# Idle matmuls laid into three gaps of TensorE in a hybrid attention and Mamba layer

## The chip, the cores and the metric

The kernel runs on one Trainium2 chip, on all 8 NeuronCores of its two dies (cores 0 to 3 and 4 to 7). Each core takes 2 of the 16 sequences and works alone; nothing is exchanged. The metric is the device time of one execution in microseconds, which is that of the slowest core. Lower is better.

## The reference

Four residual blocks act on `x` of shape (16, 256, 128), each on a layer-normed input:

```python
x = x + attention(layernorm(x), W_attn, W_proj)          # 16 heads of 8, 64 landmarks
x = x + spectral_ffn(layernorm(x), w_re, w_im, bias)     # ifft(fft(x) @ w).real + bias
x = x + mamba(layernorm(x), W_in, conv_w, conv_b, W_x, W_dt, b_dt, A_log, D, W_out)
x = x + spectral_ffn(layernorm(x), w_re, w_im, bias)

# attention: q_l, k_l = means of q and k over groups of 4 rows (the landmarks)
L = softmax(q @ k_l.T); N = softmax(q_l @ k.T)
P = iterative_inverse(softmax(q_l @ k_l.T))              # 6 steps of a matrix polynomial
y = (L @ (P @ (N @ v))) @ W_proj

# mamba: causal convolution of 4 taps, silu, 16 states for each of 256 channels
delta = softplus(u @ W_x[:, :64] @ W_dt + b_dt)
state_t = exp(delta_t * A) * state_{t-1} + delta_t * B_t * u_t
y_t = sum_n state_t[n] * C_t[n] + D * u_t
out = (y * silu(res)) @ W_out
```

## The kernel before

The two sequences of a core are two chains, `b = 0` and `b = 1`, that share every engine. Each chain has 256 rows of 128 channels, held as two tiles of 128 rows, and its own four banks of PSUM: `bank(b, k)` is bank `4 b + k`. Nothing is tiled further: every step works on a whole chain.

The order of the work is written out by hand. For each engine `ORDER` holds a list of words `step/b` or `step.k/b`, and the engine's program calls the function of each word in that order. Engines meet only through semaphores; every step begins with its waits, and an engine goes through its steps strictly in order. TensorE's list begins `xn/0 landmarks/0 xn/1 K/0`, and around the second Mamba norm it reads `f/1 delta/0 bc/0 norm/1 conv/1 res/1 x2T/1 b.0/0 duT/0 b.1/0 delta/1 bc/1`.

The steps that the text below speaks of, with the line of their instructions in the profile:

- `xn` (`turn_xn`, L403): transposes of the normalised rows, twice; it waits for VectorE's `a_xn`. The first x of a chain comes by DMA, VectorE takes its statistics, ScalarE and VectorE form the inverse deviation, and VectorE writes `a_xn`.
- `landmarks` (`landmarks_k_q`): projections of the pooled rows to landmarks (L411), which wait for VectorE's `xpool`; then those of all rows to k (L417) and q (L421).
- `delta` (L623) and `bc` (L632, L636): the projections of the Mamba input `u` to delta, B and C.
- `norm` (`turn_m`, L380): two transposes of the normalised Mamba input `m_xn`; ScalarE copies them into `xpT`, from which `conv` (L596, L599) convolves and `res` (L607) projects. `x2T` (L380 too) transposes the rows themselves.
- `b` (`pick_b`, L672) picks rows of B, `duT` (L644) transposes delta times u.

An idle matmul multiplies a tile `idle` of zeros (bf16, 128 columns of weights, 512 columns of data) into a bank that is free at that time. Nothing reads the result. The table `IDLE` holds how many of them stand ahead of which step, one number for each chain:

```python
            def keep_busy(dst, n):

                for _ in range(n):
                    pe.matmul(dst[:, :], idle[:, 0:P], idle[:, :], start=True, stop=True)
```

Before the change nine stand at the very start of TensorE's program (`"x"`) and one ahead of the first `xn`; all other entries are 0. In `turn_xn` and `turn_m` they are issued ahead of the wait for the normalised rows. In the profile they are L394.

Of the kernel before, what the change touches and what calls it, by code (L numbers as in the profile page):

```python
# [21 lines left out]
NITER = 6  # L22
# [8 lines left out]
C0 = 64  # L31
SLOTS = 4

IDLE = {"x": (9, 0), "xn": (1, 0), "K": (0, 0), "N": (0, 0), "Y0": (0, 0), "square": (0,) * 2 * NITER,
        "cube": (0,) * 2 * NITER, "proj": (0, 0), "norm": (0, 0), "conv": (0, 0),
        "delta": (0, 0), "b": (0, 0)}
SPARE = B - 1
POOL_UNITS = (range(NU), range(NU - 1))
# [123 lines left out]
def hybrid_layer_kernel(nc, x, W_attn, W_proj, W_in, conv_w, conv_b, W_x, W_dt, b_dt, A_log, D, W_out,  # L162
                        w_re, w_im, bias, tab, dft, xt, turned_w, wx_t, out):
    ctx = ExitStack()
    with ctx:
# [124 lines left out]
        def bank(b, k):  # L290
            return PS[:, 4 * b + k, :]
# [85 lines left out]
        def _(pe):  # L377
# [13 lines left out]
# [5 lines that stand above are left out]
            def turn_xn(b, _):  # L396
                if b == 0:
                    keep_busy(bank(1, 2), IDLE["xn"][b])
                pe.wait_ge(S["a_xn_ready"], b + 1)
# [6 lines left out]
            def landmarks(b):  # L406
                pe.wait_ge(I["qkv_in"], 16)

                pe.wait_ge(S["xpool_ready"], b + 1)
                for n in range(2):  # L410
                    mm = pe.matmul(bank(b, 2 + n)[:, 0:NL], wqkv[:, n * C:(n + 1) * C], xpool[b][:, :],  # L411
                                   start=True, stop=True)
                mm.then_inc(S["lm_ps"], 1)

            def k_rows(b):
                pe.wait_ge(S["a_xT_ready"], b + 1)
                pe.matmul(bank(b, 0)[:, 0:T], wqkv[:, C:2 * C], a_xT[b][:, :], start=True, stop=True  # L417
                          ).then_inc(S["k_ps"], 1)

            def q_rows(b):  # L420
                pe.matmul(bank(b, 1)[:, 0:T], wqkv[:, 0:C], a_xT[b][:, :], start=True, stop=True  # L421
                          ).then_inc(S["q_ps"], 1)
# [9 lines left out]
            def K_scores(b, _):  # L432
                pe.wait_ge(S["qz_ready"], b + 1)
                pe.wait_ge(S["klu_ready"], b + 1)
                keep_busy(bank(b, 2), IDLE["K"][b])
                pe.sem_inc(heads_go, 1)
# [6 lines left out]
            def N_scores(b, j):  # L443
# [4 lines left out]
                else:  # L448

                    pe.wait_ge(S["K_sub"], b + 1)  # L450
                keep_busy(bank(b, 2 * j), IDLE["N"][b])
                pe.sem_inc(heads_go, 1)
# [42 lines left out]
            def by_head(b, lhs, rhs, c0, done):  # L495

                order = [(s, 4 * s + p) for p in range(4) for s in range(2)]
                order += [(1 - s, 4 * s + p) for p in range(4) for s in range(2)]
                pe.sem_inc(heads_go, 1)
                for s, q in order:  # L500
                    h = slice(s * NL, (s + 1) * NL)
                    mm = pe.matmul(pairs(b)[h, q, c0:ZC], lhs[b][h, q, 0:NL], rhs[b][h, q, c0:ZC],  # L502
                                   start=True, stop=True)
                mm.then_inc(done, 1)

            def first_Y(b, _):

                keep_busy(bank(b, 2), IDLE["Y0"][b])
                if b == SPARE:
# [4 lines left out]
            def square(b, j):  # L514
                pe.wait_ge(E["Y_ready"][b], j + 1)
                keep_busy(bank(b, 2), IDLE["square"][NITER * b + j])
                by_head(b, Yz, Yz, 0, E["sq_ps"][b])

            def cube(b, j):
                pe.wait_ge(E["S_ready"][b], j + 1)  # L520
                keep_busy(bank(b, 2), IDLE["cube"][NITER * b + j])
                by_head(b, Sz, Sz, 0, E["cube_ps"][b])
# [230 lines left out]
                mm.then_inc(I["folds_ps"], 1)  # L753

            def landmarks_k_q(b, _):
                landmarks(b)
                k_rows(b)
                q_rows(b)

            pe.wait_ge(I["idle_ready"], 1)  # L760
            keep_busy(bank(1, 2), IDLE["x"][0])
            pe.wait_ge(I["ident_in"], 16)
            steps = {"xn": turn_xn, "landmarks": landmarks_k_q, "K": K_scores, "v": v_rows, "N": N_scores,
                     "NT": turn_N, "sums": column_sums, "N_values": N_values, "w": turn_w, "Y0": first_Y, "square": square, "cube":
                     cube, "L": L_scores, "LT": turn_L, "L_sums": L_sums, "L_values": L_values, "proj": project_y, "f":
# [642 lines left out]
```

## Time and profile before

| | us |
|---|---|
| median of 3 runs | 156.12 (155.84 to 157.53) |
| the profiled execution's own time | 157.8 |
| span of its slowest core (core 3) | 155.1 |
| what lies around that span (157.8 - 155.1) | 2.7 |
| spans of its 8 cores | 151.6 to 155.1 |
| busy on the page's core: TensorE, VectorE, ScalarE, GpSimd | 140.5, 126.5, 83.9, 61.4 |

The profiled execution is 1.7 us above the median. The page is taken from the slowest of the cores; spans and granted clocks of the others can be read too. The granted clock is the share of full speed that the chip lets TensorE have; here it is 1.00 or 0.50 of 2.4 GHz, and numbers between come from stretches in which it changed. At the very start the column reads 1.00 although the idle matmuls there are spaced at half speed: it shows no level before the first change.

### The profile page before, as it was taken

What the parts mean: (1) busy time and instruction counts of PE and PEld (TensorE: products, weight loads), DVE (VectorE), ACT (ScalarE), POOL (GpSimd) and SP (SyncE); (2) the same over time, 40 slices, a digit from 0 to 9 for tenths busy, and PEclk for the clock granted to TensorE, in tenths of its full rate; (3) what the DMA queues carried; (4) which work ended last, traced back from release to release, by engine and by line L of the source; (5) the groups of instructions that cost most, each with busy time, mean ns of one, the idle gap of its engine ahead of it and who ended that gap; (6) DMA issues with size and microseconds to landing.
All of it is one profiled execution on the core that took longest, in us unless ns stands there. A gap on an engine that the chain in (4) does not pass through costs nothing.

```text
span 154.9 us, 3689 instructions; the slowest of 8 cores (151.6 to 155.1 us)
## 1 busy us (share of the span) xinstructions
PE 140.5 (91%) x1484; PEld 101.9 (66%) x1484; DVE 126.5 (82%) x219; ACT 83.9 (54%) x203; POOL 61.4 (40%) x57
## 2 busy tenths in 40 slices
PE   6599999999999999999979786866999999999991
PEld 2288767777997988887767574535547546645781
DVE  0848997579777778668878789999999999999983
ACT  3334696313544551526388759999995798030011
POOL 8021309404367156101000000601999599896100
PEclk9959999999999999999999689999999999999999
DMA  5778300000000000000000180028345651000002
GB/s 106 157 186 145 69 2 4 4 2 4 0 4 4 4 0 4 4 4 0 4 0 0 22 225 31 0 61 246 92 82 61 120 129 34 0 0 0 0 0 68
DMA packets 8048, 7.28 MB, mean 47 GB/s; under 512 B 2496, under 2 KB 5728, under 8 KB 8032
## 3 DMA queue, kind: packets, MB, share of 16 engines
q1 hardware_dynamic: 7888, 6.99, 20.2%
q8 instruction: 11, 0.18, 0.5%
q10 hardware_dynamic: 144, 0.07, 0.2%
q14 instruction: 5, 0.04, 0.1%
HBM read 6.76 MB, written 0.29 MB: 46 GB/s over the span
## 4 chain that ended last, share of the span: by engine, by line
PE 70%; ACT 8%; DVE 7%; DMA 6%; issue 4%; POOL 3%; DVEq 0%; POOLq 0%
PE PS L502 18%; PE PS L691 14%; PE PS L657 5%; DMA c_ring<-c_dram 3%; POOL arena L1051 3%; PE PS L599 3%; PE PS L539 3%; PE PS L465 3%; PE PS L545 3%; PE PS L455 3%; PE PS L387 2%; ACT arena L943 2%; DMA xin<-in_L_attn_a_x 2%; PE PS L439 2%; PE PS L484 1%
## 5 line engine op out<-in xcount | busy, mean ns | idle before, releaser
L1051 POOL TENSOR_TENSOR arena<-arena,c_ring 128x1024 f32<-128x1024 f32 x15 | 35.0, 2360 | 36.9 <-DVE arena L1328 36.9
L1328 DVE TENSOR_TENSOR_SCAN arena<-arena,PS 128x1024 f32<-128x1024 f32 x16 | 35.9, 2276 | 0.1
L943 ACT ACTIVATE arena<-delta,negA 128x255 f32<-128x255 f32 x64 | 26.8, 494 | 9.7 <-DVE arena L1328 9.7
L502 PEld LDWEIGHTS PS<-work 64*64 64x64 f32 x832 | 27.3, 133 | 4.1 <-issue 3.4
L502 PE MATMUL PS<-work 64*64 64x72 f32 x832 | 29.3, 225 | 0.0
L691 PE MATMUL PS<-arena,tb 128*128 128x512 f32 x60 | 28.0, 599 | 0.9 <-POOL arena L1051 0.8
L1036 POOL TENSOR_TENSOR work<-work 128x576 f32<-128x576 f32 (+1 forms) x12 | 14.6, 1228 | 21.0 <-DVE work L1161 17.7
L691 PEld LDWEIGHTS PS<-arena,tb 128*128 128x128 f32 x60 | 10.8, 190 | 11.7 <-issue 8.5
L779 ACT ACTIVATE work<-work 128x576 f32<-128x576 f32 (+1 forms) x12 | 7.1, 605 | 11.2 <-DVE work L1169 11.2
L657 PE MATMUL PS<-arena 128*128 128x256 f32 x48 | 11.6, 385 | 1.4 <-DVE arena L1328 1.4
L787 ACT ACTIVATE chains<-mv,eps_c 128x2 f32<-128x2 f32 x8 | 2.4, 297 | 18.9 <-DVE mv L1072 18.9
L1312 DVE TENSOR_TENSOR PS<-PS,du 128x1024 f32<-128x1024 f32 x10 | 12.1, 1224 | 0.5
L657 PEld LDWEIGHTS PS<-arena 128*128 128x128 f32 x48 | 8.7, 190 | 4.7 <-issue 3.8
L1161 DVE SCALAR_TENSOR_TENSOR work<-work,PS 128x576 f32<-128x576 f32 x12 | 9.0, 751 | 2.8 <-PE PS L502 2.7
L1169 DVE SCALAR_TENSOR_TENSOR work<-PS,work 128x576 f32<-128x576 f32 x10 | 7.6, 756 | 2.3 <-POOL work L1036 1.3
L779 ACT ACTIVATE arena<-PS 128x512 f32<-128x512 f32 (+1 forms) x10 | 7.9, 789 | 0.5 <-PE PS L465 0.5
L779 ACT ACTIVATE arena<-tb,bT 128x128 f32<-128x128 f32 x24 | 7.6, 388 | 0.0
L856 ACT ACTIVATE arena<-arena 128x1024 f32<-128x1024 f32 x4 | 4.2, 1054 | 5.1 <-DVE arena L1192 5.1
L836 ACT ACTIVATE arena<-PS,nmaxN 128x256 f32<-128x256 f32 x16 | 6.3, 537 | 0.0
L1185 DVE TENSOR_REDUCE nmaxL<-PS 128x16 f32<-128x1024 f32 x4 | 4.9, 1225 | 1.4 <-PE PS L539 1.4
L1023 POOL TENSOR_TENSOR c_ring<-klu,tb 128x512 f32<-128x512 f32 x2 | 2.1, 1042 | 9.8 <-ACT klu L779 9.8
L672 PE MATMUL PS<-bcs,pick_s 128*128 128x256 bf16 x20 | 3.8, 274 | 1.8 <-DVE PS L1312 1.4
(184 smaller groups left out, 240.3 us busy)
## 6 DMA issues: line engine op xcount, KB each, us to landing
c_ring<-c_dram SPq DMA_DIRECT2D x16, 256.0 KB, 5.9
df<-in_dft SPq DMA_DIRECT2D x1, 320.0 KB, 3.1
xin<-in_L_attn_a_x SPq DMA_DIRECT2D x2, 128.0 KB, 3.2
win<-in_L_attn_b_W_in SPq DMA_DIRECT2D x1, 256.0 KB, 4.3
convw_b<-in_L_attn_b_conv_w SPq DMA_DIRECT2D x1, 256.0 KB, 5.1
xT<-in_xT SPq DMA_DIRECT2D x2, 128.0 KB, 3.6
out_x<-m_xn SPq DMA_DIRECT2D x2, 128.0 KB, 1.8
wqkv<-in_L_attn_a_W_attn SPq DMA_DIRECT2D x1, 192.0 KB, 4.1
```

The source lines that it names most:

```text
L502: mm = pe.matmul(pairs(b)[h, q, c0:ZC], lhs[b][h, q, 0:NL], rhs[b][h, q, c0:ZC], start=True, stop=True)
L657: mm = pe.matmul(banks(b, 2, 2)[:, d, :].rearrange("p (n t) -> p n t", t=T)[:, :, t * P:(t + 1) * P], duT[b][:, t, d * P:(d + 1) * P], dia ...
L691: mm = pe.matmul(bank(b, 0), ident, hc[b][:, k % 2, :, n, :], start=(k == 0 and n == 0), stop=(k == NU - 1 and n == NQ - 1))
L779: return act.activation(dst, src, ACT.Copy, scale=scale)
L836: ins = act.activation(EN[b][:, 4 * s + 2 * j + i, :], bank(b, 2 * j + s)[:, i * T:(i + 1) * T], ACT.Exp, bias=nmaxN[b][:, 4 * j + n:4 * j ...
L943: ins = act.activation(dA[b][:, k % 2, d, n, 1:T], delta[b][:, d, 1:T], ACT.Exp, scale=negA[:, d, NQ * k + n:NQ * k + n + 1])
L1036: pool.tensor_tensor(Gz[b][:, :, c0:ZC], Gz[b][:, :, c0:ZC], Sz[b][:, :, c0:ZC], ALU.subtract).then_inc(E["G_ready"][b], 1)
L1051: pool.tensor_tensor(hc[b][:, k % 2].rearrange("p d n t -> p d (n t)"), hst[b][:, k % 2].rearrange("p d n t -> p d (n t)"), c_ring[b][:, k ...
L1161: dve.scalar_tensor_tensor(out=Sz[b][:, :, :], in0=Yz[b][:, :, :], scalar=Y_IN_S, in1=pairs(b)[:, :, 0:ZC], op0=ALU.mult, op1=ALU.add).the ...
L1169: dve.scalar_tensor_tensor(out=Yz[b][:, :, :], in0=pairs(b)[:, :, 0:ZC], scalar=SS_IN_Y, in1=Gz[b][:, :, :], op0=ALU.mult, op1=ALU.add).th ...
L1312: dve.tensor_tensor(driven(b), bank(b, 1).rearrange("p (n t) -> p n t", t=T).unsqueeze(1) .broadcast_to([P, DT, NQ, T]), du[b][:, :, :].un ...
L1328: dve.tensor_tensor_scan(flat(hst[b][:, k % 2]), flat(dA[b][:, k % 2]), flat(driven(b)), 0.0, ALU.mult, ALU.add).then_inc(E["h_ready"][b], 1)
```

## The change

Three numbers of `IDLE` change, and one call of `keep_busy` is new. Ten idle matmuls in place of nine stand at the very start (eleven in a row with the one of `xn`); one stands ahead of the landmark projections of chain 0, in front of their waits; three stand ahead of the Mamba transposes of chain 1, in front of the wait for `m_xn`. The computation is the same.

```diff
-IDLE = {"x": (9, 0), "xn": (1, 0), "K": (0, 0), "N": (0, 0), "Y0": (0, 0), "square": (0,) * 2 * NITER,
-        "cube": (0,) * 2 * NITER, "proj": (0, 0), "norm": (0, 0), "conv": (0, 0),
+IDLE = {"x": (10, 0), "xn": (1, 0), "pool": (1, 0), "K": (0, 0), "N": (0, 0), "Y0": (0, 0), "square": (0,) * 2 * NITER,
+        "cube": (0,) * 2 * NITER, "proj": (0, 0), "norm": (0, 3), "conv": (0, 0),
         "delta": (0, 0), "b": (0, 0)}
...
             def landmarks_k_q(b, _):
+                if b == 0:
+                    keep_busy(bank(1, 2), IDLE["pool"][b])
                 landmarks(b)
                 k_rows(b)
                 q_rows(b)
```

On TensorE, at the start of its program (`idle` is the tile of zeros, `xpool` the pooled rows, `a_xT` the transposed ones):

```order
 L376 UNCONDITIONAL_BRANCH
-L394 MATMUL PS<-idle 128x512 x10
+L394 MATMUL PS<-idle 128x512 x11
 L403 MATMUL PS<-tb,a_xn 128x128 x4
+L394 MATMUL PS<-idle 128x512
 L411 MATMUL PS<-xpool,wqkv 128x64 x2
 L417 MATMUL PS<-a_xT,wqkv 128x256
```

Eleven now stand in a row where ten stood, and one is new between the transposes and the landmark projections.

On TensorE, at the second Mamba norm (`wbc` and `wx` are the weights of B and C, `m_xn` the normalised rows):

```order
 L632 MATMUL PS<-u,wbc 80x256 x2
 L636 MATMUL PS<-wx,u 128x16 x4
+L394 MATMUL PS<-idle 128x512 x3
 L380 MATMUL PS<-tb,m_xn 128x128 x2
 L596 MATMUL PS<-xpT,win 128x259
```

Three are new between the C projections of chain 0 and the transposes of chain 1; no other instruction moved.

## Rows read from the trace of the kernel before

**Rows 1.** The page: busy time by engine; TensorE's clock in 40 slices; shares of the last chain.

```profile
PE 140.5 (91%) x1484; PEld 101.9 (66%) x1484; DVE 126.5 (82%) x219; ACT 83.9 (54%) x203; POOL 61.4 (40%) x57
...
PEclk9959999999999999999999689999999999999999
...
PE 70%; ACT 8%; DVE 7%; DMA 6%; issue 4%; POOL 3%; DVEq 0%; POOLq 0%
```

**Rows 2.** List of cores: span and mean granted TensorE clock.

```profile
core 0: 153.1 us, clock 0.989
...
core 2: 154.9 us, clock 0.978
core 3: 155.1 us, clock 0.977
core 4: 153.2 us, clock 0.988
core 5: 151.6 us, clock 1.000
...
core 7: 152.1 us, clock 1.000
```

**Rows 3.** Core 3, stretches: length, PE busy (instructions), granted clock, DMA share, GB/s.

```profile
8.00:11.00 3.00, 3.00 (x11) 0.50 0.90 234
11.00:12.00 1.00, 1.00 (x16) 0.82 0.26 63
...
87.00:89.50 2.50, 2.50 (x7) 0.50 0.10 14
```

**Rows 4.** Core 3 in order of time, the start: start, length, engine, line; idle before.

```profile
1.19 3.96 PE L394 MATMUL PS<-idle 128*128 128x512 bf16 x10 [1.19 <-DVE one_c L1366]
...
3.73 0.15 PEld L394 LDWEIGHTS PS<-idle 128*128 128x128 bf16 x1 [0.28 <-issue]
...
4.15 0.15 PEld L394 LDWEIGHTS PS<-idle 128*128 128x128 bf16 x1 [0.28 <-issue]
...
6.21 0.66 PE L403 MATMUL PS<-tb,a_xn 128*128 128x128 f32 x4 [1.06 <-DVE a_xn L1092]
...
7.48 0.67 PE L411 MATMUL PS<-xpool,wqkv 128*128 128x64 f32 x4 [0.61 <-DVE xpool L1098]
```

**Rows 5.** Core 4, TensorE in order of time, the start.

```profile
1.19 4.45 PE L394 MATMUL PS<-idle 128*128 128x512 bf16 x10 [1.19 <-DVE one_c L1366]
6.31 0.66 PE L403 MATMUL PS<-tb,a_xn 128*128 128x128 f32 x4 [0.67 <-DVE a_xn L1092]
7.58 0.63 PE L411 MATMUL PS<-xpool,wqkv 128*128 128x64 f32 x4 [0.61 <-DVE xpool L1098]
```

**Rows 6.** Core 3, TensorE in order of time, the second Mamba transposes.

```profile
83.93 0.96 PE L636 MATMUL PS<-wx,u 128*128 128x16 f32 x8
85.68 0.44 PE L380 MATMUL PS<-tb,m_xn 128*128 128x128 f32 x2 [0.79 <-DVE m_xn L1092]
86.68 1.20 PE L596 MATMUL PS<-xpT,win 128*128 128x259 f32 x2 [0.56 <-ACT xpT L779]
```

**Rows 7.** Core 4, TensorE in order of time, from those transposes on.

```profile
84.14 0.44 PE L380 MATMUL PS<-tb,m_xn 128*128 128x128 f32 x2 [0.79 <-DVE m_xn L1092]
...
91.11 0.39 PE L672 MATMUL PS<-bcs,pick_s 128*128 128x256 bf16 x2 [0.98 <-DVE PS L1312]
91.99 1.62 PE L623 MATMUL PS<-u,wxdt 128*128 128x256 f32 x3 [0.49 <-DVE u L1270]
```

**Rows 8.** Core 7, TensorE in order of time, the same transposes.

```profile
84.08 0.44 PE L380 MATMUL PS<-tb,m_xn 128*128 128x128 f32 x2 [0.79 <-DVE m_xn L1092]
```

**Rows 9.** Core 0, TensorE in order of time, the same transposes.

```profile
83.87 0.44 PE L380 MATMUL PS<-tb,m_xn 128*128 128x128 f32 x2 [0.79 <-DVE m_xn L1092]
```

**Rows 10.** Core 4, stretches as in group 3, the late one.

```profile
92.00:95.00 3.00, 3.00 (x7) 0.50 0.35 136
```

**Rows 11.** Core 0, TensorE in order of time, the start.

```profile
5.74 0.95 PE L403 MATMUL PS<-tb,a_xn 128*128 128x128 f32 x4
```

## The prediction

> **What bounds the kernel now.** I read four views in this order: the page's busy shares and clock row, the list of cores, TensorE's instructions in order of time on several cores, and its granted clock in short stretches. The page shows TensorE busy for 91% of the span and 70% of the chain that ended last [rows 1], so whatever slows TensorE is mostly paid in full. Its clock row shows two dips, near slice 3 and near slice 23. The list of cores says that these dips are not the same everywhere [rows 2]: cores 5 and 7 ran at a clock of 1.000 and took 151.6 and 152.1 us, cores 0 and 4 ran at 0.989 and 0.988 and took 153.1 and 153.2, cores 2 and 3 at 0.978 and 0.977 took 154.9 and 155.1. The time of the kernel is that of its slowest core, so the subject of this change is how many low stretches the unluckiest core catches, not what an average core does.
>
> **Three low stretches and their prices.** First, an early one. On core 3 the granted clock is 0.50 from 8 to 11 us, the lower of its two levels (1.2 of 2.4 GHz), and on its way back in the microsecond after [rows 3]. Before it the ten idle matmuls were over at 5.15, TensorE idled 1.06 us until the first transposes and 0.61 us until the landmark projections, 1.67 in sum [rows 4]. Core 4 idled 0.67 and 0.61, 1.28 in sum, and shows no early fall [rows 5]. From the landmark projections to the second Mamba transposes core 3 needs 85.68 - 7.48 = 78.20 us, core 4 84.14 - 7.58 = 76.56 [rows 4 to 7]: the early stretch costs 1.64 us, all of it carried on.
>
> Second, one at the second Mamba transposes. On core 3 the clock is 0.50 from 87 to 89.5 [rows 3]; before it come gaps of 0.79 and 0.56 us, with only the short transposes between them [rows 6]. Core 7 has the same transposes at 84.08 and keeps its clock; it needs 152.1 - 84.08 = 68.0 us from there to its end. Core 0 needs 153.1 - 83.87 = 69.2, core 3 155.1 - 85.68 = 69.4 [rows 2, 6, 8, 9]. Price: 1.2 to 1.4 us.
>
> Third, one that nothing in the change touches. Core 4 passes the transposes without loss and then has 0.50 from 92 to 95, after gaps of 0.98 and 0.49 us ahead of the second picks and of the delta projections of chain 1 [rows 7, 10]. It needs 153.2 - 84.14 = 69.1 us to its end, 1.0 or 1.1 more than core 7.
>
> The gaps are nearly equal on all cores, yet each low stretch hits only some cores, so a gap alone does not decide; how it lies in time on that core does. The Trainium skill, page "TensorE: Matmul & The Clock Gate", Part 4 (PE-mode transpose), says that transposes do not count as busy time for the clock in the way matmuls do. By it the place before core 4's fall is weaker than its busy time looks, since transposes of x2 and of du stand there, and a core that is helped at the norm may well fall here; this speaks for 155.8 and against 154.9 below. No row separates it from the gaps themselves.
>
> **The change, part by part.** *What an idle matmul costs.* On core 3 the weight loads of the idle matmuls start at 3.73 and 4.15, 0.42 to 0.43 us apart, which is 512 columns at the low level; at the high level half of it, 0.21 to 0.22, is my estimate from those rows [rows 4]. They have no reader and no wait of their own, so they cost only where TensorE would otherwise have started something earlier.
>
> *The tenth at the start* (with the one ahead of the first transposes eleven in a row). At the low level they occupy TensorE up to 1.19 + 11 x 0.43 = 5.92 us. On core 4 the transposes start at 6.31, on core 3 at 6.21: covered by the wait for the normalised rows [rows 4, 5]. Core 0, whose input came early, started them at 5.74 [rows 11]: it loses about 0.2 us, its landmark projections go from 7.30 to about 7.5, which is where the other cores already are (7.48, 7.58). Cost on the slowest core: nothing; if the cover were gone, up to 0.43. On core 3 the eleventh shortens the gap of 1.06 by 0.22.
>
> *The one ahead of the landmark projections.* It stands behind the transposes of xn and ahead of a wait for the pooled rows, a gap of 0.61 on both cores. It takes 0.22, at the low level 0.43: covered either way. DVE's pooling and ScalarE's copy, which end that gap, don't depend on it. Core 3's two gaps would sum to 1.67 - 0.44 = 1.23 us, just under the 1.28 of core 4 that kept its clock. So I take the early stretch as gone, gain 1.64 on a core that had it, and keep 0 as the other end, since 1.23 against 1.28 is a thin margin.
>
> *The three ahead of the second Mamba transposes.* They follow the B and C projections and stand before the wait for the normalised rows; the gap is 0.79 us. Three at the high level take 0.65, so 0.14 is left and the transposes start when they did. Queued behind them are the transposes, ScalarE's copy and the convolution, which are on the chain; at the low level they would take 3 x 0.43 = 1.29 and push all of that back by 0.5. On core 0 the fall comes after the transposes (its convolution matmuls are the first slow ones), so the three run at the high level. They fill the larger of the gaps ahead of the fall with the densest work that TensorE does. I take this stretch as gone, gain 1.2 to 1.4 on a core that had it, 0 at the other end.
>
> **The sum.** Against the profiled execution's own time: 157.8 us with a slowest core of 155.1, so 2.7 us lie around the span. Cores 2 and 3 lose both stretches: 155.1 - 1.64 - 1.4 = 152.1. Core 0 loses one: 153.1 - 1.2 + 0.2 = 152.1. Core 4 keeps its own: 153.2, and it is now the slowest; 153.2 + 2.7 = 155.9. The median of the runs shown, 156.12, is 1.7 below the profiled one: its slowest core took about 153.4, a core with one stretch of 1.0 to 1.4 on top of 152.1. The change thus takes away the double case (157.5 and 157.8 look like it) and the single one at the norm, but not the single one at 92 us. Since core 4 also started its landmark projections 0.1 later than most, I forecast 155.8 us, 0.2% under the median.
>
> **The rivals.** *All stretches gone:* the slowest core is then one without any loss, whose end goes by its input's landing, 152.1 to 152.2, and the time 154.9. For it: cores 5 and 7 ran so, and only one core in eight had the late stretch. Against it: all eight must miss it, and a core that keeps its clock at the norm reaches the late place with the chance to lose it there. Core 0 is such a one.
>
> *The early stretch stays on some core:* 152.1 + 1.6 + 2.7 = 156.4. For it speaks the thin margin, and that inputs can land later than in this run.
>
> *The change does not do what it says:* the idle matmuls read zeros and write a bank that nobody reads; if they did not hold the clock, nothing moves and the time is 156.1, up to 157.8 where both stretches meet. Against it: on core 3 the clock had risen before anything but idle matmuls had run (ten in 3.96 us, on core 4 in 4.45) [rows 4, 5].
>
> *Slower:* the fall comes earlier, so that the three at the second transposes run at the low level and overrun their gap: 0.5 on top of a core that has both stretches, 155.1 + 0.5 + 2.7 = 158.3. It decides from the point at which three take more than 0.79 us, that is once more than one of them is at the low level, and on core 3 the fall would have to come over a microsecond earlier than it does. Speaks for it that the extra early work moves the starts of cores such as core 0; against it that no core shows a fall there.
>
> **How the numbers follow.** Forecast (late stretch stays on some core, 155.7 to 156.0) 0.50; all gone (154.7 to 155.0) 0.25; early one stays 0.12; no effect 0.08; overrun 0.05. The range of 154.7 to 156.6 takes in the first three, 0.87, and the lower part of the fourth. A measurement of this kernel can tell about 1% from no change. 1% below the median is 154.6, reached only by the lower edge of the all-gone case or if before comes out higher than its three runs: 0.16. 1% above is 157.7: the overrun, 0.04. Within 1%: 0.80.
>
> **What the profile after would show.** Eleven idle matmuls at the start; one between L403 and L411 and three between L636 and L380, with L411 and L380 starting no later after their releasers than before. Granted clock 1.00 on every core from 7 to 12 us and from 84 to 90 us; the slowest core with a stretch of 0.50 near 92 or none. From the landmark projections to the second Mamba transposes 76.6 us on every core. The prediction is wrong if a core still falls at 8 us or at the norm, if the late stretch appears nowhere in several runs, or if a new one appears elsewhere.

## The result and the profile after

| | before | after |
|---|---|---|
| median of the first comparison, us | 156.55 (155.84 to 157.53, 4 runs) | 154.99 (154.65 to 155.75, 4 runs) |
| ratio | | 0.9887 (0.9839 to 0.9935) |
| median of a second comparison, us | 156.71 (29 runs) | 155.72 (12 runs) |
| ratio | | 0.9939 (0.9905 to 0.9973) |

The kernel became faster, by 1.1% in the first comparison and by 0.6% in the longer second one. The profiled execution took 155.75 us. The medians in this document are over all executions; the ratios, and the counts where nothing else is said, are over those in which neither die is over 1% longer than the other at a lower clock and the time is within 1.5% of the kernel's fastest.

The page of after, its busy row and its clock row, to be held against [rows 1]: the dip near slice 3 is gone, the one near slice 23 has moved to slice 25, and there is a new one at slices 27 and 28.

```profile
PE 141.9 (92%) x1488; PEld 102.9 (67%) x1489; DVE 126.5 (82%) x219; ACT 84.2 (55%) x203; POOL 61.3 (40%) x57
...
PEclk9999999999999999999999995977999999999999
```

The list of cores of after, against [rows 2]:

```profile
core 0: 153.2 us, clock 0.989
core 1: 153.2 us, clock 0.989
core 2: 153.9 us, clock 0.977
core 3: 152.0 us, clock 1.000
...
core 5: 153.8 us, clock 0.977
...
core 7: 152.1 us, clock 0.997
```

A mean clock of 0.989 is one low stretch; 0.977 is two, or one of twice the length, as on one core further below. No core reaches 154.9 any more, but cores 2 and 5 still have two stretches, which the prediction did not expect of any.

Core 7 of after in order of time on TensorE, first the start and then the second Mamba transposes:

```profile
1.19 4.06 PE L394 MATMUL PS<-idle 128*128 128x512 bf16 x11 [1.19 <-DVE one_c L1368]
6.21 0.66 PE L403 MATMUL PS<-tb,a_xn 128*128 128x128 f32 x4 [0.96 <-DVE a_xn L1094]
6.71 0.38 PE L394 MATMUL PS<-idle 128*128 128x512 bf16 x1
7.48 0.63 PE L411 MATMUL PS<-xpool,wqkv 128*128 128x64 f32 x4 [0.39 <-DVE xpool L1100]
```

```profile
83.10 0.81 PE L394 MATMUL PS<-idle 128*128 128x512 bf16 x3
84.04 0.44 PE L380 MATMUL PS<-tb,m_xn 128*128 128x128 f32 x2
85.04 0.68 PE L596 MATMUL PS<-xpT,win 128*128 128x259 f32 x2 [0.57 <-ACT xpT L781]
```

The new idle matmuls are where they should be, and on core 7 they hold nobody up: from L411 to L380 core 7 needs 84.04 - 7.48 = 76.56 us, as core 4 did before [rows 5, 7]. Its gaps at the start sum to 0.96 + 0.39 = 1.35 us, more than the 1.28 that the prediction took for the safe side, and the clock held all the same; it ends at 152.1 as core 7 did before [rows 2, 8]. At the start this does not hold for every core. On six of the eight the transposes now stand directly behind the idle matmuls, without a wait, as on core 2:

```profile
5.86 1.03 PE L403 MATMUL PS<-tb,a_xn 128*128 128x128 f32 x4
```

On core 3 of before they had waited 1.06 us; in executions in which the input comes early, the eleventh is not covered by that wait.

The granted clock of core 2 of after in stretches, and then its transposes of du (columns as in rows 3 and 4):

```profile
82.00:91.00 9.00, 6.62 (x37) 1.00 0.26 62
92.50:95.00 2.50, 2.50 (x8) 0.50 0.25 96
96.00:102.00 6.00, 4.25 (x22) 1.00 0.01 3
102.50:105.50 3.00, 3.00 (x10) 0.50 0.92 242
```

```profile
102.32 1.11 PE L644 MATMUL PS<-tb,du 128*128 128x128 f32 x4 [2.07 <-DVE du L1300]
```

The clock holds at the norm, and in the same way at the start on all eight cores. It falls at 92 us, at the place where core 4 of before lost it [rows 10], on cores 0, 1, 2 and 5. On cores 2 and 5 it falls again at 102.3, after 2.07 us in which TensorE waits for du. That wait alone does not decide: core 1, which fell at 92 too, waits longer and keeps its clock.

```profile
102.32 0.65 PE L644 MATMUL PS<-tb,du 128*128 128x128 f32 x4 [2.12 <-DVE du L1300]
```

Core 1 needs 153.2 - 84.0 = 69.2 us from the second Mamba transposes to its end, core 2 153.9 - 84.06 = 69.8, core 7 68.1: the stretch at 92 costs 1.1 and the one at 102 another 0.6.

### The profile page after: what moved, and what is told of

It reads as the page before. It is cut to its first block, busy times and chain, and to the rows that moved or that the text cites. A ratio compares the mean times of both kernels' runs of the same rounds, so it can differ in the third digit from the quotient of the medians.

```text
span 153.9 us, 3698 instructions; the slowest of 8 cores (151.4 to 153.9 us)
## 1 busy us (share of the span) xinstructions
PE 141.9 (92%) x1488; PEld 102.9 (67%) x1489; DVE 126.5 (82%) x219; ACT 84.2 (55%) x203; POOL 61.3 (40%) x57
## 4 chain that ended last, share of the span: by engine, by line
PE 72%; DVE 10%; ACT 5%; DMA 5%; issue 4%; POOL 3%; DVEq 0%; POOLq 0%
PE PS L502 18%; PE PS L691 14%; PE PS L657 5%; DMA c_ring<-c_dram 4%; PE PS L623 4%; PE PS L394 3%; POOL arena L1053 3%; PE PS L539 3%; PE PS L465 3%; PE PS L545 3%; PE PS L455 3%; PE PS L387 2%; PE PS L439 1%; PE PS L484 1%; PE PS L552 1%
## 5 line engine op out<-in xcount | busy, mean ns | idle before, releaser
L657 PE MATMUL PS<-arena 128*128 128x256 f32 x48 | 12.6, 414 | 0.1
L657 PEld LDWEIGHTS PS<-arena 128*128 128x128 f32 x48 | 9.8, 211 | 3.6 <-issue 2.2
L394 PE MATMUL PS<-idle 128*128 128x512 bf16 x14 | 5.9, 578 | 1.3 <-DVE one_c L1368 1.2
L623 PE MATMUL PS<-u,wxdt 128*128 128x256 f32 x16 | 5.6, 510 | 1.5 <-DVE u L1272 1.5
```

The costliest lines, as they stand in the source:

```text
L623: mm = pe.matmul(bank(b, 0)[:, e * T:(e + 1) * T], wxdt[:, d, e * P:(e + 1) * P], u[b][:, d, :], start=(d == 0), stop=(d == DT - 1))
L657: mm = pe.matmul(banks(b, 2, 2)[:, d, :].rearrange("p (n t) -> p n t", t=T)[:, :, t * P:(t + 1) * P], duT[b][:, t, d * P:(d + 1) * P], dia ...
```

## The experiments

All are the changed kernel with other numbers in `IDLE`; the computation is that of the reference in each. Only the numbers named are shown in the diffs. The first four ran beside the same runs of the kernel before, and so did each later set of four; the medians of the kernel before in the three sets are 156.71, 156.96 and 156.91 us.

**The early additions alone.**

```diff
-"norm": (0, 3)
+"norm": (0, 0)
```

> The ten at the start and the one ahead of the landmark projections stay, the three at the second Mamba transposes are gone. My theory: each addition prevents the low stretch right behind its own gap and nothing else. So no core has a granted clock of 0.50 from 8 to 11 us, some cores have one at 84 to 90 us or at 92, each worth 1.0 to 1.4 us, and the slowest core takes 153.2 to 153.5 us; time 155.0 to 155.3, nearly that of the whole change (154.99), since the late stretch at 92 us, which costs about as much as the one at the norm, is the limit of both. Rival: the gain comes from the norm; then the time goes back most of the way to 156.5.

Measured 155.49 us (155.22 to 155.69, 12 runs), ratio 0.9937 (0.9912 to 0.9963). The list of cores and the clock of core 3:

```profile
core 3: 153.4 us, clock 0.989
core 4: 153.3 us, clock 0.989
```

```profile
7.00:12.00 5.00, 4.61 (x40) 1.00 0.68 121
85.50:88.50 3.00, 3.00 (x8) 0.50 0.25 40
```

No core falls early; four fall at 85 us and one at 91. Of 96 core executions 41 have no low stretch, 55 have one and none has two. The time is above the expected 155.0 to 155.3, since a core with one stretch went up to 153.8, but the point stands: the early additions alone give all that the whole change gives (0.9939 beside the same runs).

**The norm alone.**

```diff
-"x": (10, 0), "pool": (1, 0)
+"x": (9, 0), "pool": (0, 0)
```

> The three at the second Mamba transposes stay, the start is as before (nine and one, none ahead of the landmark projections). My theory: the early stretch of 1.6 us comes back on one or more of the eight cores in most executions, so the slowest core takes 153.7 to 154.9 and the time is 155.6 to 156.6, at most 0.5% under before. Rival that the gain comes from the norm: about 155.0.

Measured 156.49 us (155.44 to 161.07, 12 runs), ratio 0.9964 (0.9926 to 1.0001); the 7 executions behind the ratio have a median of 155.87. The interval takes in no change and also the 0.9939 of the whole change. No core of its profile fell at the norm, four fell at 91 to 92.5; cores with two stretches are in 5 of the 7 executions kept. So this run alone does not rule out that the norm gives part of the gain; what speaks against it is that the early additions reach 0.9937 without the norm. Core 7, the slowest of the profile, shows the early fall after gaps of 0.98 and 0.61 us, it lasts twice as long as the others, and the core ends at 155.7 us, so the early stretch can cost more than the 1.64 us of the prediction:

```profile
6.58 0.66 PE L403 MATMUL PS<-tb,a_xn 128*128 128x128 f32 x4 [0.98 <-DVE a_xn L1094]
7.85 0.63 PE L411 MATMUL PS<-xpool,wqkv 128*128 128x64 f32 x4 [0.61 <-DVE xpool L1100]
```

```profile
9.00:15.00 6.00, 6.00 (x32) 0.50 0.73 162
```

**The later gaps filled too.**

```diff
-"delta": (0, 0), "b": (0, 0)
+"delta": (0, 2), "b": (2, 1)
```

> The whole change and five more idle matmuls: two ahead of the first picks of B rows of chain 0 (gap 0.67 us), two ahead of the delta projections of chain 1 (gap 0.49), one ahead of the first picks of chain 1 (gap 0.40). My theory: the stretch at 92 us goes too, and the one at 102 mostly; every core takes 151.4 to 152.2 us from end to end, time 153.9 to 154.1, 0.6% under the whole change. Rival: a prevented stretch only moves to the next weak place, and the slowest core stays at 153 or more, time 154.8 to 155.2. Second rival: the two ahead of the delta projections overrun their 0.49 and push it by 0.1 to 0.2 us on every core.

Measured 154.30 us (154.21 to 154.67, 5 runs), ratio 0.9863 (0.9817 to 0.9909). Three of the cores, the slowest among them:

```profile
core 3: 151.6 us, clock 1.000
core 4: 152.5 us, clock 1.000
...
core 7: 151.7 us, clock 1.000
```

Of 40 core executions none has a low stretch, and the time spreads over 0.5 us instead of 1.5. So a prevented stretch does not always find another place: with all these places filled it found none. The two ahead of the delta projections fit into their gap, as core 7 shows:

```profile
90.82 0.59 PE L394 MATMUL PS<-idle 128*128 128x512 bf16 x2
91.38 1.99 PE L623 MATMUL PS<-u,wxdt 128*128 128x256 f32 x8
```

The time is 0.2 above the expected 153.9 to 154.1: cores without any stretch end at up to 152.8, not 152.2. In the profile the slowest is core 4, whose start is

```profile
6.25 0.95 PE L403 MATMUL PS<-tb,a_xn 128*128 128x128 f32 x4 [0.19 <-DVE a_xn L1094]
...
7.81 0.63 PE L411 MATMUL PS<-xpool,wqkv 128*128 128x64 f32 x4 [0.39 <-DVE xpool L1100]
```

Its transposes ran partly at half speed (0.95 us, 0.66 at full), and its landmark projections started at 7.81, against 7.58 on the latest core shown of before [rows 5].

**The changed kernel again.**

> The changed kernel itself once more, on the chip and beside the runs of the kernel before that the other three share. Expected 154.7 to 155.2 with the slowest core at 152.9 to 153.9, and the kernel before at 156.1 to 157.5. Were the first comparison luck of a few executions, the two would meet within 0.5%.

Measured 155.72 us (12 runs), ratio 0.9939, not the 154.7 to 155.2 expected; the first four runs had been lucky ones, though the gain is still there. Of 80 core executions 27 have one stretch and 12 have two, and 8 of 10 executions contain a core with two. In the profile these cores (0 and 6) fall at 92 and again at 102:

```profile
84.00:90.00 6.00, 4.67 (x24) 1.00 0.11 37
92.50:95.00 2.50, 2.50 (x7) 0.50 0.14 54
102.50:105.50 3.00, 3.00 (x10) 0.50 0.90 154
```

**The later fills without the norm.**

```diff
-"norm": (0, 3)
+"norm": (0, 0)
```

against the kernel with the later gaps filled.

> The kernel with the later gaps filled, less the three idle matmuls ahead of the second Mamba transposes. My theory: the low stretch at the norm (85 us) was only traded for the one at 92 as long as that place was bare; with 92 filled the three are worth their full price. So some core of eight falls at 85 to 87 us in most executions, costing 1.2 to 1.4 us: 155.1 to 155.5 against 154.3 with them. Rival: the three are idle in every sense and the kernel stays at 154.2 to 154.5.

Measured 155.42 us (12 runs), ratio 0.9934 (0.9905 to 0.9963). Six cores fall at 84.7 to 85.5 us in the profile; 51 of 88 core executions have one stretch. So the three at the norm are worth 1.1 us (155.42 against 154.30) where the later places are filled, and nothing where they are bare (155.72 with them, 155.49 without).

```profile
86.00:88.50 2.50, 2.50 (x8) 0.50 0.10 34
90.00:106.00 16.00, 12.10 (x60) 1.00 0.38 114
```

**Six at the norm.**

```diff
-"norm": (0, 3)
+"norm": (0, 6)
```

> The kernel with the later gaps filled and six idle matmuls ahead of the second Mamba transposes in place of three. It prices the overrun that the prediction's slower rival spoke of. Six take 1.29 us at full clock, the gap holds three and 0.1 to 0.15 us more, so the transposes start 0.4 to 0.5 us later on every core and all of it is carried to the end: 154.7 to 154.8, with the granted clock at 1.00 everywhere. Rival: the wait of the transposes is not on the path that sets the end, and the time stays at 154.3.

Measured 154.48 us (6 runs) against 154.30 of the kernel with three, no low stretch in 40 core executions. Core 6, without and with the three more, the idle matmuls and what follows:

```profile
83.06 0.81 PE L394 MATMUL PS<-idle 128*128 128x512 bf16 x3
84.00 0.44 PE L380 MATMUL PS<-tb,m_xn 128*128 128x128 f32 x2
```

```profile
83.01 1.46 PE L394 MATMUL PS<-idle 128*128 128x512 bf16 x6
84.30 0.38 PE L380 MATMUL PS<-tb,m_xn 128*128 128x128 f32 x2
```

The overrun is 0.3 us, less than the 0.4 to 0.5 expected: three had left more room than the idle column says. It was expected to be carried to the end, and this is not seen: the two medians differ by 0.2 us, and by 0.03 (154.33 against 154.30) over the executions behind the ratios, both within the spread of either.

**One early addition at a time**, on the kernel with the later gaps filled.

```diff
-"pool": (1, 0)        # first kernel
+"pool": (0, 0)
-"x": (10, 0)          # second kernel
+"x": (9, 0)
```

> The kernel with the later gaps filled, less the one idle matmul ahead of the landmark projections; the ten (eleven in a row) at the very start stay. The two gaps of the start then sum to 1.45 us where the input lands as on core 3 of the kernel before. It tells which of the two early additions holds the clock. If both are needed: the early stretch returns on a core in eight or more, 155.7 to 156.0 in part of the executions. If the eleventh alone does it: 154.3.

Measured 154.43 us (154.18 to 161.23, 7 runs); one of 40 core executions has a stretch.

> The kernel with the later gaps filled, nine idle matmuls in place of ten at the start (ten in a row); the one ahead of the landmark projections stays. The gaps of the start again sum to 1.45 us. If both additions are needed: 155.7 to 156.0 in part of the executions. If the one ahead of the landmark projections alone does it: 154.3, or up to 0.2 us less, as cores with an early input are no longer held up by the eleventh.

Measured 154.11 us (6 runs), ratio 0.9851 (0.9792 to 0.991); none of 40 has a stretch. With either addition alone early stretches are rare, against 6 in 56 with neither (next run); one in 40 is few to tell from that. In the two kernels with the one ahead of the landmark projections that follow, one core of eight falls early in each profile, so this addition alone does not remove the early stretch. Without the eleventh idle matmul the median is 0.2 us lower than with all fills, which is within the spread.

**The start as before**, everything else filled.

```diff
-"x": (10, 0), "pool": (1, 0)
+"x": (9, 0), "pool": (0, 0)
```

> Norm and later gaps filled, the start exactly as in the kernel before: nine and one, none ahead of the landmark projections. All that is left to lose is the early stretch, so it shows alone. My theory: it hits at least one of eight cores in a good half of the executions, at 8 to 9 us, price 1.6 us: time 155.7 to 155.9 in those, 154.1 to 154.3 in the others; core executions with one low stretch 8 to 15 in a hundred. Rival that the two early additions are not what removed it: no core falls at 8 us, as in the kernels with one of the two.

Measured 155.63 us (154.17 to 158.95, 12 runs), ratio 0.9971 (0.9918 to 1.0024). Outside the profiled execution, which is told of at the end, 6 of 56 core executions have one stretch; those cores took 153.5 to 153.8, some 1.7 over those without, and the five of seven executions that had such a core took 155.4 to 155.6 us, the two without one 154.2 and 154.6. That points to the early stretch alone, since every later place is filled, though no profile shows where these six fell: one core in nine, but with eight cores most executions.

**Which late gap matters.**

```diff
-"x": (10, 0), "delta": (0, 2), "b": (2, 1)
+"x": (9, 0), "delta": (0, 0), "b": (2, 0)        # first kernel
+"x": (9, 0), "delta": (0, 2), "b": (0, 0)        # second kernel
```

> One idle matmul ahead of the landmark projections, nine and one at the start, three at the norm, and of the later fills only the two ahead of the first picks of B rows of chain 0 (gap 0.67 us); none ahead of the delta projections of chain 1. It tells which gap makes the late place weak. If the summed idle time counts, filling either gap is enough: 154.0 to 154.3. If what stands last ahead of the fall counts, the stretch at 92 us is back: 155.2 to 155.6.

Measured 155.85 us (12 runs), ratio 0.9948 (0.9912 to 0.9985); 16 of 72 core executions have one or two stretches. In the profile core 3 falls at 92:

```profile
92.00:95.00 3.00, 3.00 (x8) 0.50 0.23 82
```

It ends at 153.2 us. The slowest core is another, core 5, which falls early (its clock row in 40 slices and its line in the list); so early stretches too hold the time of this kernel above the 155.2 to 155.6 expected for the case that came true:

```profile
PEclk9959999999999999999999999999999999999999
...
core 5: 154.0 us, clock 0.989
```

> As the one before, but of the later fills only the two ahead of the delta projections of chain 1 (gap 0.49 us). If the summed idle time counts: 154.0 to 154.3 and no core below 0.995 of granted clock. If not: some cores fall near 92 us or, since the first picks of chain 1 have no filler, at 102, and the time is 155.0 to 155.6.

Measured 154.24 us (7 runs), ratio 0.9847 (0.9783 to 0.9912); one of 48 has a stretch, an early one:

```profile
9.00:11.00 2.00, 2.00 (x8) 0.50 0.81 224
84.00:106.00 22.00, 17.10 (x86) 1.00 0.26 70
```

It is core 1, which idled 1.25 us ahead of its first transposes. Core 5 idled 1.37 there, with the same 0.39 ahead of the landmark projections, and kept its clock:

```profile
6.67 0.66 PE L403 MATMUL PS<-tb,a_xn 128*128 128x128 f32 x4 [1.25 <-DVE a_xn L1094]
```

```profile
6.21 0.66 PE L403 MATMUL PS<-tb,a_xn 128*128 128x128 f32 x4 [1.37 <-DVE a_xn L1094]
```

So, at the late place, the summed idle time alone is not what counts. Filling 0.43 of the 0.67 us ahead of the first picks leaves the fall at 92 in place; filling the last 0.49 us, directly ahead of the delta projections, removes it. This rests on one pair of kernels. And the fall at 102, whose own gap is filled in neither, goes with it: no core of 48 has two stretches.

**A leaner start.**

```diff
-"x": (10, 0), "pool": (1, 0)
+"x": (8, 0), "pool": (2, 0)
```

> The kernel with the later gaps filled, eight idle matmuls at the start in place of ten (nine in a row), two ahead of the landmark projections in place of one. Nine end their issue at 1.19 + 9 x 0.43 = 5.06 us, before any core's transposes are due, so no core is held up; two take 0.43 us of the gap of 0.61. My theory: 154.0, the best of all, at most 0.1 us under nine and one. Rival: cores start their transposes at the low level, since the clock rises later with less work ahead of it, and then lose 0.3 us or fall at 8 us: 154.4 or more.

Measured 154.96 us (7 runs), ratio 0.9888 (0.9826 to 0.995): my theory missed, the rival was right. Core 1 in order of time, core 5 likewise, core 4, and the lines of the first two in the list:

```profile
6.35 1.11 PE L403 MATMUL PS<-tb,a_xn 128*128 128x128 f32 x4 [1.14 <-DVE a_xn L1094]
...
8.11 1.05 PE L411 MATMUL PS<-xpool,wqkv 128*128 128x64 f32 x4
```

```profile
5.81 0.66 PE L403 MATMUL PS<-tb,a_xn 128*128 128x128 f32 x4 [0.60 <-DVE a_xn L1094]
```

```profile
6.09 0.66 PE L403 MATMUL PS<-tb,a_xn 128*128 128x128 f32 x4 [1.14 <-DVE a_xn L1094]
```

```profile
core 1: 153.8 us, clock 1.000
...
core 5: 151.7 us, clock 1.000
```

The transposes of core 1 take 1.11 us, those of core 5 0.66, and the landmark projections of core 1 take 1.05 where 0.63 is usual: its clock had not risen yet after nine idle matmuls and a gap of 1.14 us. Core 4 had the same gap and ran its transposes at full speed, so the gap does not decide. Cores 2 and 6 went as core 1 did; the three end at 153.0 to 153.8 us, the other five at 151.7 to 151.9. The list shows 1.000 for core 1 all the same. A filler at the start thus does two things: it holds the clock, and before that it raises it; nine in a row were too few for the second on three cores of eight.

## Why the prediction was right, and where it was not

*Time and sign.* The 154.99 us of the first comparison lies in the range of 154.7 to 156.6, the 155.72 of the second at the forecast of 155.8. But the forecast said 0.2% under before, within 1%, and the gain is 0.6 to 1.1%; a gain of over 1% had been given 0.16. So the time came out and the gain was sized too small. That 155.72 lies so close to 155.8 is luck: the slowest core came out 0.6 us longer than the sum had it, and what lies around its span 0.9 shorter (both below).

*The early stretch: right.* Gone from every profiled core of the changed kernel, in two profiles. Its price, 1.64 us from one core, came out as 1.7, and once, on a core whose stretch lasted 6 us, as more. The margin of 1.23 against 1.28 us in the summed gaps meant little: core 7 of after kept its clock with 1.35, and in the last kernel but one a core kept it with 1.37 + 0.39 = 1.76 where another fell with 1.64. Whether both additions are needed is not settled; with either one alone the early stretch became rare, but with the one ahead of the landmark projections alone it still came.

*The stretch at the norm: right as to the clock, and as to the three fitting their gap.* No core fell there in any profile with three idle matmuls. The wrong part is its value in the sum. Alone it gives nothing that the comparison can tell (0.9964), and on top of the early additions nothing either. Its price of 1.2 us a core is real, though: with the later places filled the three are worth 1.1.

*The late stretch stays: right*, and more of it than said. Before, one core in eight had it in the profile; after, four of eight and six of eight. The chance that the prediction saw for a core that keeps its clock at the norm, to lose it there instead, was the rule.

*Missed: the place at 102.* The sum let the slowest core have one stretch after the change. In the second comparison 8 of 10 executions had a core with two, in the profile at 92 and 102, with a median slowest span of 153.8 against the 153.2 of the sum. By the prediction's own last sentence a new stretch elsewhere is a sign that it is wrong.

*Missed: the term around the span.* The sum took 2.7 us from the one profiled execution of before. Over the executions kept before and after it is 1.9 and 1.8 us in the median; it reached 2.3 to 2.9 in 8 of 39 executions of before, and no run shows why. Two errors came of it. The forecast carried 0.9 us too much; with 1.8, its 153.1 to 153.2 gives 154.9 to 155.0, which is the first comparison's 154.99. And reading the median of before as 156.1 - 2.7 = 153.4, a slowest core with one stretch, was not safe: at 1.9 it is 154.2, and the kept executions of the second comparison have 154.5, a core with two. There 14 of 18 executions had such a core (154.3 to 155.4 us); in the two later sets of runs of the same kernel it was 5 of 10 and 2 of 11. The prediction put the double case down as the unlucky execution; it was the usual one where the change was measured, though not everywhere, and the change removes it or makes it the cheaper pair of 92 and 102. That accounts for the undersized gain: 154.5 to 153.8 us of the slowest core in the second comparison.

*The rule on transposes* (the Trainium skill, "TensorE: Matmul & The Clock Gate", Part 4). The prediction leant on it to hold the late place for weaker than its busy time looks. The late place did prove weak on half of the cores and more. No run here took transposes away or put matmuls in their place, so whether they count for less than matmuls stays open.

*The slower rival* did not occur: no core fell ahead of the three. Three at half speed occupy TensorE as long as six at full speed; the prediction priced that at 0.5 us, and six pushed the next step by 0.3, of which nothing is seen at the end.

*Open.* Why a fall at 92 is followed by one at 102 and why that one is gone when only 92 is prevented. The low stretch itself delays TensorE and lengthens the wait ahead of the transposes of du, which was 2.07 us on core 2 of after and 1.12 on core 7, and this fits, but cores 0 and 1 of after waited 2.12 us and did not fall, and no run filled the wait alone.

The version with nine and one at the start, one ahead of the landmark projections, three at the norm and the later gaps filled (two ahead of the first picks of chain 0, two ahead of the second delta projections, one ahead of the first picks of chain 1) is the fastest that ran: 154.11 us, 1.5% under before (0.9851) and 0.2 us under the one with the eleventh idle matmul, which is within the spread. The first point of the last section speaks for keeping the eleventh.

## What to carry to other kernels

On eight cores the time here was nearly always that of a core with the most low stretches, so count stretches per core over several executions, and price a fix by how often the slowest core is one that it helps; one profile gives the price of a stretch, not how often it comes, and how often it came differed between sets of runs of one and the same kernel. A filler at one weak place is worth little while the next place on the same path is bare: fill all of them before judging one, and try the filler directly ahead of the dense work first, which is where it helped here. Take what lies around the span from several executions too.

## What the runs showed that was not expected

- Counted over all executions, also those that the ratios leave out: with the start as before (nine and one) 23 of 93 executions had a core that took 156.5 to 157.3 us, mostly at a mean clock of 1.000, and each of them took 158.5 us or more. With the one ahead of the landmark projections added it was 3 of 25, with eleven in a row none of 58. No profile shows such a core, so what it did stays open. But part of the gain may lie here, outside the ratios, and the eleventh idle matmul, which looks useless in them, may be what brings that part.
- The price of a low stretch differs by its place: 1.6 to 1.7 us at the start, 1.2 at the norm, 1.1 at 92, 0.6 at 102. How much of TensorE's work on the path falls into it may be the reason; no run tests this.
- A mean clock of 1.000 does not prove full speed: before the first change the column reads 1.00, and core 1 of the leaner start ran its first real matmuls at half speed and ended 1.9 to 2.1 us after the cores that did not.
- In the profiled execution with the start as before all eight cores were granted 0.95 from about 6 us on, a level seen in no other profile here, and took 153.5 to 154.1 us instead of 151.6 to 152.5. Core 0:

```profile
12.00:14.00 2.00, 2.00 (x17) 0.95 0.97 145
```
